# Reordered loads, transpositions and low-rank products in the two feed-forwards of a ViT tower

## The edit

`ffn`: loads 0 and 1 are issued first; from then on the load of chunk t+2 goes in front of the store of chunk t-1 and waits for chunk t's residual alone. The transpositions of chunk t+1 go behind up(t, 2), and their third part is copied by ScalarE one slice later. `lowc` of chunk t-1 is transposed in slice 0 of chunk t, into the free half of bank `X[1]`. GpSimd's split and residual are three instructions of 192 elements.
`expert_ffn`: the same order of loads and transpositions; the split moves from VectorE (behind fp32 transpositions) to GpSimd (ahead of nine 16-bit ones); the three residual sums on VectorE become one; the fetch of `places` (used by attention 1) moves from the start of the stage to the end of its chunk 0.
`route`, `expert_ffn`, attention 1: rows of the sorted tensors are 192 elements wide, so the second load per chunk in `route` and the second store in `expert_ffn` are gone.

```diff
+def run_loads(eng, n, body):
+    body(0, 0, n > 2, False)
+    pairs = max(0, (n - 3) // 2)
+    if pairs:
+        with eng.Fori(0, pairs) as pair:
+            body(pair * 2 + 1, 1, True, True)
+            body(pair * 2 + 2, 0, True, True)
+    for t in range(2 * pairs + 1, n + 1):
+        body(t, t % 2, t + 2 < n, True)
...
@@ ffn @@
-    FRONT = 3
-    LOWT = 5
+    FRONT = 2
-    lowT_bank = G[:, 0:CHUNK // 2].bitcast(F16)
+    lowT_bank = halves_of(X[1], 1)
...
                 if front:
-                    wait(sp, xres_ready, t)
-                    load(t + 1, j)
+                    sp.wait_ge(xres_ready, t + 1)
+                    load(t + 2, i)
                 if tail:
                     sp.wait_ge(h_ready, CT * t)
                     sp.dma_start(tok_view(dst_d, t - 1), hout[j][:, :, :]).then_inc(stored[j], 16)
             load(0, 0)
-            run(sp, body)
+            load(1, 1)
+            run_loads(sp, NC, body)
...
             def transposes(t, i):
                 pe.wait_ge(xsp_ready, t + 1)
                 wait(pe, xs_ready, 2 * t)
+                wait(pe, lowT_ready, t - 1)
...
+                    if n == 0 and tail:
+                        low_transposes(t - 1)
                     if n == 0 and core:
                         gate_products(t, i)
-                    if n == LOWT:
-                        pe.wait_ge(gate_step, GS * (t + 1))
-                        for c in range(CT):
-                            ins = nc.tensor.transpose(lowT_bank[0:3 * LR, c * P:c * P + P], lowc[:, c, :], ident16[:, :])
-                        ins.then_inc(lowT_done, 1)
...
@@ ffn, ScalarE @@
+                    if n == 0 and tail:
+                        low_transposed(t - 1, j)
                     if n == 0:
                         act.wait_ge(gate_done, t + 1)
...
                     if n == FRONT and front:
-                        transposed(t + 1, j)
-                    if n == LOWT:
-                        act.wait_ge(lowT_done, t + 1)
-                        nc.scalar.activation(lowT[i][:, :], lowT_bank[0:3 * LR, :], ACT.Copy).then_inc(lowT_ready, 1)
+                        first_parts(t + 1, j)
+                    if n == FRONT + 1 and front:
+                        third_part(t + 1, j)
...
@@ expert_ffn @@
-    FRONT = 3
+    FRONT = 2
...
             def transposes(t, i):
-                pe.wait_ge(loaded[i], loads_until(t, i))
-                for a in range(2):
-                    wait(pe, xl_ready, 2 * (t - 1) + a + 1)
+                pe.wait_ge(xsp_ready, t + 1)
+                wait(pe, xs_ready, 2 * t)
+                for m in range(3):
                     for c in range(CT):
-                        ins = nc.tensor.transpose(X[a][:, c * P:c * P + P], xtok[i][:, c, a * EA:a * EA + P],
-                                                  ident[:, :])
-                    ins.then_inc(xT_done, 1)
+                        ins = nc.tensor.transpose(halves_of(X[m // 2], m % 2)[:, c * P:c * P + P],
+                                                  xsp[:, c, m * P:m * P + P], ident16[:, :])
+                    if m:
+                        ins.then_inc(xT_done, 1)
...
+                    if isinstance(t, int) and t == 0 and n == SL - 1:
+                        load_places()
...
+            def split(t, i):
+                pool.wait_ge(loaded[i], loads_until(t, i))
+                wait(pool, xT_done, 2 * t)
+                pool.tensor_tensor(settle[:, 1:2], settle[:, 0:1], settle[:, 0:1], ALU.add)
+                pool.tensor_copy(xsp[:, :, 0:E], xtok[i][:, :, :]).then_inc(xhi_ready, 1)
+                pool.wait_ge(xhi_ready, t + 1)
+                pool.tensor_tensor(xsp[:, :, E:2 * P], xtok[i][:, :, EA:E], xsp[:, :, EA:E], ALU.subtract)
+                pool.tensor_tensor(xsp[:, :, 2 * P:3 * P], xtok[i][:, :, 0:EA], xsp[:, :, 0:EA],
+                                   ALU.subtract).then_inc(xsp_ready, 1)
...
             def body(t, i, front, core, tail):
+                j = 1 - i
+                if front:
+                    split(t + 1, j)
                 if tail:
                     pool.wait_ge(st_ready, NS * t)
                     pool.tensor_tensor(rstd[:, :], ve[:, :], mhalf[:, :], ALU.pow).then_inc(rstd_ready, 1)
+                if front:
+                    residual(t + 1, j)
```

More of the change, by code:

```diff
@@ L167, in attention @@
     n_ = lambda s: f"a{layer}_{s}"
-    xtok = [sb(n_(f"xtok{i}"), [P, 2, 256 if not L0 else E], F32) for i in range(2)]
+    xtok = [sb(n_(f"xtok{i}"), [P, 2, E], F32) for i in range(2)]
     xsp = sb(n_("xsp"), [P, 2, 2 * E], F16)
@@ L988, in body, with low_transposes @@
                         down(d[0], i if n >= LAG else j, d[1])
+                    if n == 0 and tail:
+                        low_transposes(t - 1)
                     if n == 0 and core:
                         gate_products(t, i)
-                    if n == LOWT:
-                        pe.wait_ge(gate_step, GS * (t + 1))
-                        for c in range(CT):
-                            ins = nc.tensor.transpose(lowT_bank[0:3 * LR, c * P:c * P + P], lowc[:, c, :], ident16[:, :])
-                        ins.then_inc(lowT_done, 1)
+            def low_transposes(t):
+                pe.wait_ge(gate_step, GS * (t + 1))
+                for c in range(CT):
+                    ins = nc.tensor.transpose(lowT_bank[0:3 * LR, c * P:c * P + P], lowc[:, c, :], ident16[:, :])
+                ins.then_inc(lowT_done, 1)
             def gate_products(t, i):
-                wait(pe, lowT_ready, t)
+                wait(pe, low_ready, t)
+                wait(pe, gate_step, GS * (t - 1) + 1 if isinstance(t, int) else GS * t - (GS - 1))
                 for c in range(CT):
@@ L1022, in body @@
                 j = 1 - i
-                if not core:
-                    return
-                for n in range(SL):
+                for n in range(SL if core else 1):
+                    if not core:
+                        low_transposed(t - 1, j)
+                        return
                     act.wait_ge(up_done, t * SL + n + 1)
@@ L1051, in hidden_free @@
                     act.wait_ge(down_done, t * (KD - 1) + n - (1 if n < 2 else 2))
-            transposed(0, 0)
+            first_parts(0, 0)
+            third_part(0, 0)
             run(act, body)
@@ L1178, in split @@
                 pool.wait_ge(xhi_ready, t + 1)
-                pool.tensor_tensor(xsp[:, :, E:2 * E], xtok[i][:, :, :], xsp[:, :, 0:E], ALU.subtract).then_inc(xsp_ready, 1)
+                for c in range(CT):
+                    ins = pool.tensor_tensor(xsp[:, c, E:2 * E], xtok[i][:, c, :], xsp[:, c, 0:E], ALU.subtract)
+                ins.then_inc(xsp_ready, 1)
             def residual(t, i):
                 wait(pool, y_read, t - 1)
-                pool.tensor_tensor(xres[i][:, :, :], xtok[i][:, :, :],
-                                   W["b2"][:, 0:1, :].broadcast_to([P, CT, E]), ALU.add).then_inc(xres_ready, 1)
+                for c in range(CT):
+                    ins = pool.tensor_tensor(xres[i][:, c, :], xtok[i][:, c, :], W["b2"][:, 0, :], ALU.add)
+                ins.then_inc(xres_ready, 1)
             pool.wait_ge(const_ready, 1)
@@ L1221, in route @@
     tri, ones = sb(n_("tri"), [P, P], F16), sb(n_("ones"), [P, P], F16)
-    xtok = [sb(n_(f"xtok{i}"), [P, CT, 256], F32) for i in range(RING)]
+    xtok = [sb(n_(f"xtok{i}"), [P, CT, E], F32) for i in range(RING)]
     xT = [sb(n_(f"xT{i}"), [P, 2, CHUNK], F32) for i in range(2)]
@@ L1442, in _, with expert_ffn @@
                 pool.wait_ge(scattered[i], 16 * CT * len(range(i, NC, RING)))
-def expert_ffn(nc, NC, NB, src_d, dst_d, place_d, places, W, table, ident, sem, sb, pb):
+def expert_ffn(nc, NC, NB, src_d, dst_d, place_d, places, W, table, ident16, sem, sb, pb):
     LAG = 2
-    FRONT = 3
+    FRONT = 2
     SL = KD
@@ L1451, in expert_ffn @@
     w1h, w1l, w2h, w2l = W["w1h"], W["w1l"], W["w2h"], W["w2l"]
-    xtok = [sb(n_(f"xtok{i}"), [P, CT, 256], F32) for i in range(2)]
-    xh = [sb(n_(f"xh{i}"), [P, 2, CHUNK], F16) for i in range(2)]
-    xl = [sb(n_(f"xl{i}"), [P, CHUNK], F16) for i in range(2)]
+    xtok = [sb(n_(f"xtok{i}"), [P, CT, E], F32) for i in range(2)]
+    xsp = sb(n_("xsp"), [P, CT, 2 * E], F16)
+    xs = [sb(n_(f"xs{i}"), [P, 3, CHUNK], F16) for i in range(2)]
+    settle = sb(n_("settle"), [1, 2], F32)
     hid = [sb(n_(f"hid{i}"), [P, CHUNK], F32) for i in range(2)]
@@ L1466, in expert_ffn @@
     U = [pb(n_(f"U{i}"), [P, CHUNK], F32) for i in range(2)]
-    Y = [pb(n_(f"Y{i}"), [P, E], F32) for i in range(CT)]
-    X = [pb(n_(f"X{i}"), [P, CHUNK], F32) for i in range(2)]
+    Y = pb(n_("Y"), [P, CT, 512], F32)
+    X = [pb(n_(f"X{i}"), [P, 512], F32) for i in range(2)]
     loaded = [sem(n_(f"loaded{i}")) for i in range(2)]
@@ L1473, in expert_ffn @@
     xT_done = sem(n_("xT_done"))
-    xh_ready = sem(n_("xh_ready"))
-    xl_ready = sem(n_("xl_ready"))
+    xhi_ready = sem(n_("xhi_ready"))
```

(112 more changed lines are left out.)

38 lines of the change are left out of this document (12 added, 26 removed).

## The program it belongs to

```python
h = tok(x)                                          # patch embedding
h = layernorm(h + attention0(h))
# feed-forward 0: 4 experts, each token takes the one with the largest gate
top = argmax(h @ Wg + bg)
h = layernorm(h + (gelu(h @ W1[top] + b1[top]) @ W2[top] + b2[top]))
h = layernorm(h + attention1(concat(h, sc_token)))  # 196 more keys per image
# feed-forward 1: dense 192 -> 768 -> 192, plus 3 low-rank experts (rank 8), best 2
dense = gelu(h @ w1 + b1) @ w2 + b2
comb  = top2(softmax(h @ router_w + router_b))      # renormalized weights
low   = sum over e of comb[e] * (gelu(h @ w_down[e]) @ w_up[e])
h = layernorm(h + dense + low)
```

## Where the time went without the edit

| what | before |
|---|---|
| time, median of 3 | 3470.93 us (3469.05 to 3471.44) |
| the profiled execution | 3467.32 us, its span 3465.5 us |
| TensorE busy, share of the span | 3027.3 us, 87% |
| VectorE, ScalarE, GpSimd busy | 2422.3, 2166.8, 1763.0 us |
| mean granted TensorE clock | 0.932 of full speed |
| loads of `x_xtok` issued, first to last | 1228.1 to 1617.5 us (36) |
| loads of `f_xtok` issued, first to last | 3011.6 to 3433.2 us (33) |

### Its profile

One profiled execution on the slowest core, in us unless ns is written; L12 is line 12 of the kernel. 1 busy time (PEld: TensorE's weight loads), 2 busy tenths in 40 slices (PEclk: granted clock), 3 DMA queues, 4 the chain that ended last, 5 costly groups with the idle time before them and its releaser, 6 DMA issues. The chain is left out here.

```text
span 3465.5 us, 117972 instructions
## 1 busy us (share of the span) xinstructions
PE 3027.3 (87%) x42770; PEld 2282.7 (66%) x42771; DVE 2422.3 (70%) x5813; ACT 2166.8 (63%) x3891; POOL 1763.0 (51%) x2405
## 2 busy tenths in 40 slices
PE   5999999999996869998688888888888888688887
PEld 4777777777766857776466666666666666466665
DVE  3777777777764546666577777777777777466666
ACT  3777777777762246665366666666666666566665
POOL 2666666666655712222355555555555555444454
PEclk9999999999995589999799999999999999899999
DMA  2111111111116632222000000000000000011111
GB/s 80 49 49 52 45 51 52 44 52 52 44 33 203 205 85 70 68 72 69 12 22 17 16 16 18 19 16 16 16 20 16 16 16 20 20 41 41 48 41 45
DMA packets 170906, 162.16 MB, mean 47 GB/s; under 512 B 57726, under 2 KB 153057, under 8 KB 170689
## 3 DMA queue, kind: packets, MB, share of 16 engines
q1 hardware_dynamic: 143198, 134.91, 13.3%
q0 software_dynamic: 14992, 25.98, 2.4%
q10 hardware_dynamic: 12627, 0.05, 0.2%
HBM read 101.78 MB, written 59.13 MB: 46 GB/s over the span
## 5 line engine op out<-in xcount | busy, mean ns | idle before, releaser
L675 DVE TENSOR_REDUCE a_nmax<-a_F 69x2 f16<-69x786 f32 (+3 forms) x1152 | 1104.6, 979 | 352.8 <-PE a_F L485 200.7
L583 ACT ACTIVATE a_p<-a_S 128x788 f32<-128x788 f32 (+2 forms) x1152 | 884.9, 821 | 243.9 <-PE a_S L441 236.2
L395 PE MATMUL a_F<-a_xs,sb_attn_hi 128*128 128x197 f16 x2313 | 419.7, 266 | 12.3 <-DVE a_nmax L675 5.4
L736 POOL TENSOR_TENSOR a_settle<-a_settle 1x1 f32<-1x1 f32 x577 | 106.5, 185 | 634.7 <-DVE a_otok L689 253.5
L456 PE MATMUL a_F<-a_p,a_v 128*32 128x197 f32 (+1 forms) x6144 | 361.1, 351 | 0.2 <-DVE a_xtok L642 0.2
L395 PE MATMUL a_F<-a_xs,sb_attn_lo 128*128 128x197 f16 x1542 | 354.1, 264 | 0.0
L485 PE MATMUL a_F<-a_kq 32*128 32x197 f16 (+1 forms) x1536 | 210.3, 269 | 92.9 <-DVE a_nmax L675 62.0
L395 PEld LDWEIGHTS a_F<-a_xs,sb_attn_hi 128*128 128x128 f16 x2313 | 234.0, 103 | 67.4 <-issue 30.3
L809 POOL TENSOR_SCALAR a_h<-a_r,a_mv,a_rstd 128x192 f32<-128x192 f32 (+1 forms) x256 | 256.4, 1002 | 0.1
L797 POOL TENSOR_TENSOR a_xres<-a_xtok,sb_bo 128x384 f32<-128x384 f32 x128 | 128.5, 1004 | 246.3 <-DVE a_r L696 246.3
L485 PEld LDWEIGHTS a_F<-a_kq 32*128 32x128 f16 (+1 forms) x1536 | 82.1, 99 | 254.2 <-DVE a_nmax L675 134.8
(11 more groups left out here) (245 smaller groups left out, 8735.3 us busy)
## 6 DMA issues: line engine op xcount, KB each, us to landing
a_patch<-xp SPq DMA_DIRECT2D x64, 591.0 KB, 3.8
x_xtok<-grouped SPq DMA_DIRECT2D x36, 384.0 KB
h<-a_h SPq DMA_DIRECT2D x128, 96.0 KB
grouped<-x_h SPq DMA_DIRECT2D x36, 288.0 KB, 2.3
rt_xtok<-h SPq DMA_DIRECT2D x33, 288.0 KB, 4.2
f_xtok<-h SPq DMA_DIRECT2D x33, 288.0 KB, 3.0
out<-f_h SPq DMA_DIRECT2D x33, 288.0 KB, 2.4
rt_raw<-w SPq DMA_DIRECT2D x18, 384.0 KB, 4.1
```

Source lines behind the costliest of these rows:

```text
L395: ins = nc.tensor.matmul(out, l, rr, start=n == 0, stop=n == len(pairs) - 1, skip_group_check=True)
L583: ins = nc.scalar.activation(probs[(k * U + idx) % SETS][kt][0:m, :, :], S[0:m, :, kt * NT:kt * NT + NT], ACT.Exp, scale=scale)
L675: ins = nc.vector.tensor_reduce(out=dst, in_=src, op=ALU.max, axis=AX.X, negate=True)
```

## On the chip

The edit saved 2.2% of the run time.

The kernel became faster: 3394.28 us (median of 4, 3394.22 to 3398.22) against 3469.99 us of the kernel before on the same chip, ratio 0.9782, 95% interval 0.977 to 0.9795. That is 75.7 us less; the forecast was 97 us less (3374 us, range 3340 to 3415 us). The profiled execution took 3398.22 us, its span is 3396.1 us.

The account below looks back on a forecast made before the run. TensorE was taken to set the pace in both feed-forwards, so only its idle time could be won: 60 us dense, 27 expert, 10 for the expert start and routing, about 97 us, giving 3374 us, 8 in 10 between 3340 and 3415.

Parts of the forecast that it names:

- Dense stage, 60 us forecast: Dense feed-forward: 1.8 of 2.0 us TensorE idle time taken per chunk, 33 x 1.8, about 60 us.
- three waits of one chunk: Dense chunk, TensorE waits: split of next tokens 1.09 us, low-rank activations 0.68 us, residual sum 0.23 us.
- Expert stage, 27 us forecast for its chunks: Expert feed-forward: 0.85 us won per chunk, ScalarE may keep some: 36 x 0.75, about 27 us.
- 5 us for its start: Expert stage's start, where the second load is held while the places are fetched: may give 5 us.
- The term of the load's wait: Expert chunk: TensorE's wait for the load, 0.65 us, goes.
- The 0.20 us for cheaper transpositions: Expert chunk: nine 16-bit transpositions take 0.67 us against 0.87 us for six fp32 ones.
- GpSimd has room for the split: Expert stage: GpSimd, busy 45.6 of 200 us, has room to take the split.
- The strongest way to the other side: GpSimd's split and ScalarE's copies become the new wait; each of 69 chunks 0.4 us longer, about 3499 us.
- Route, 5 us forecast: Routing stage: narrower rows may give another 5 us.

Follow-up runs that it names:

- the light GpSimd: The kernel after, with GpSimd's low halves and residual made for two columns of each 192 only, in both feed-forwards: 3357.32 us.

## Review

### Why the prediction was right or wrong

**The main cause.** Of the 69.4 us between the two profiles 55.8 lie in the dense feed-forward: 453.9 to 398.1 us, 13.39 to 11.63 us a chunk. They need two parts of the change together, the load order and the later low-rank transpositions. The load order alone, put into the kernel before, made the dense stage 34.2 us slower (488.1 us); the later low-rank transpositions alone 3.6 us slower (457.5 us); the whole change without the later low-rank transpositions took 461.5 us there. (The two parts without the earlier token transpositions and the cut GpSimd instructions were not run, so what those add to the 55.8 us is open.) The loads in front of the stores end TensorE's wait for the split, 1.09 us a chunk, but they also move GpSimd's split to where VectorE makes the low-rank activations, which with the load order alone are then 2.3 us late for the last slice: while GpSimd works, two of VectorE's instructions in front of them take 1.16 and 1.24 us instead of 0.73 and 0.16 us. The slice more that the transpositions in the next chunk give takes up nearly all of that lateness: 0.40 us of waiting is left. The other way round, the later transpositions without the load order only lengthen the wait for the split, from 1.09 to 2.08 us.

**Dense stage, 60 us forecast, 55.8 measured: right in size, wrong in its making.** The forecast took three waits of one chunk as three terms, each removed by its own part of the change, and added them. The runs show that they are not terms: removed singly they give less than nothing. Of the three, the wait for the split went, the one for the low-rank activations fell from 0.68 to 0.40 us, and the one for the residual sum stayed at 0.23 us, although the token transpositions stand in front of the product that waits for it. In sum TensorE's idle time fell from 2.14 to 0.62 us a chunk (32.0 of 200 us at 13.39 us, 10.7 of 200 us at 11.63 us), and its busy time by 0.24 us. The forecast had closed 1.8 us of idle time; 1.52 us closed, and the busy time that made up the rest stood in no term. So the near hit of 60 and 55.8 us is in part luck.

**Expert stage, 27 us forecast for its chunks and 5 us for its start, 11.5 measured for the whole: the term that was mis-sized.** This is nearly all of the 21 us by which the forecast was off. The chunk fell by 0.41 us, not by 0.75 us. It had been read as 10.5 us from 19 chunks in a stretch of 200 us; the starts of one instruction per chunk give 11.04 us, since a stretch can show one chunk's work more than it holds. That touches no term of the sum. The term of the load's wait held: with the load order alone the chunk fell by 0.85 us. The 0.20 us for cheaper transpositions are not seen: TensorE was busy 10.08 us a chunk with the load order alone and fp32 transpositions (197.84 of 200 us at 10.19 us), 10.15 us in the kernel after (190.95 of 200 us at 10.63 us). The step that failed is that GpSimd has room for the split. Its time did have room, with 45.6 of 200 us busy. But while it runs, VectorE's instructions take longer: the normalization 837 ns each instead of 374 ns, which delays the low half of the hidden values behind it, and TensorE's down product and ScalarE's gelu wait for that. Here is that path in one chunk of the kernel after, as a timeline:

```profile
1446.62 0.51 POOL L1733 TENSOR_TENSOR x_settle<-x_settle 1x1 f32<-1x1 f32 x1
1447.01 2.36 DVE L1692 TENSOR_SCALAR x_h<-x_acc,x_mv,x_rstd 128x192 f32<-128x192 f32 x3
1447.08 0.65 POOL L1734 CAST x_xsp<-x_xtok 128x576 f16<-128x576 f32 x1
...
1448.32 0.93 POOL L1737 TENSOR_TENSOR x_xsp<-x_xtok,x_xsp 128x384 f16<-128x384 f32 x1
...
1449.28 1.01 DVE L1684 TENSOR_TENSOR x_hl<-x_hid,x_hh 128x384 f16<-128x384 f32 x2
...
1449.98 0.26 PE L1592 MATMUL x_Y<-sb_w_hi,x_hh 128*128 x1 [0.28 <-DVE x_hl L1684]
1450.03 0.58 ACT L1649 ACTIVATE x_hid<-x_U,sb_b 128x384 f32<-128x384 f32 x1 [0.44 <-DVE x_hl L1684]
```

With the load order alone the expert stage took 397.0 us. So everything else that was done to it (the split on GpSimd, 16-bit transpositions, one residual sum, the later fetch, narrow rows) cost 20.4 us of the 31.9 that the order had won. With about half of GpSimd's work left out (its low halves and its residual, 90.0 to 41.6 of 200 us busy) the stage took 407.5 us, which puts up to 9.9 of the 20.4 us down to the stretched VectorE; with the transpositions one slice later it took 421.7 us, so putting them back wins nothing; with the fetch of the places put back at the start it took 413.2 us. Of the rest, some 0.2 us a chunk (7 us in all) stand where the loop over pairs of chunks turns: TensorE stands 0.60 us there in every second chunk, in the kernel after and with the light GpSimd alike, and 0.24 us with the load order alone. What makes that turn longer is open.

**The strongest way to the other side** named GpSimd's split and ScalarE's copies as a new wait. The first is what happened, by way of VectorE and not by a late split: the token transpositions never wait for it in the steady part. It was priced as a loss of everything, and it was a loss of part. Of the second no wait is seen in the steady part: at the one place where the profile names ScalarE, the turn of the loop, the gelu that TensorE needs had ended some 1.5 us before TensorE came to stand.

**The start of the expert stage, 5 us forecast, nothing won.** The step that failed took the second load to be held up while the places are fetched. In the kernel before, the tokens of the second and third chunk were transposed at 1242.0 and 1252.6 us without a wait; TensorE waited 3.1 us for those of the fourth, at 1265.9 us, whose load was issued only at 1260.7 us, behind a store. That wait is gone in the kernel after, but with the fetch behind chunk 0 ScalarE stands for 5.1 us and TensorE for 2.8 us instead. The two waits of TensorE, in the kernel before and in the kernel after:

```profile
1265.89 1.54 PE L1564 MATMUL x_X<-sb_ident,x_xtok 128*128 128x128 f32 x6 [3.14 <-DMA x_xtok<-grouped]
```

```profile
1247.01 0.66 PE L1578 MATMUL x_U<-x_xs,sb_w_hi 128*128 128x384 f16 x3 [2.76 <-ACT x_hid L1649]
```

With the fetch put back the whole took 3392.5 us against 3394.3, no difference that these runs can tell.

**Route, 5 us forecast, 6.7 measured:** right. It took 172.7 to 176.8 us in the three kernels with wide rows and 165.2 to 167.1 us in the five with narrow ones; the narrow rows were not run by themselves.

### What to carry to other kernels

Waits of one engine inside one loop are seldom terms of a sum: a load made earlier moves every engine's work after it, so test the parts singly before believing any of them; here each of two parts alone gained nothing in the dense stage, and the whole change, which needs both, 56 us. When work is moved to an engine with free time, ask what its neighbour does in those microseconds: here, while GpSimd worked, VectorE's instructions took up to nearly eight times as long (0.156 to 1.235 us). Where one part of a change wins and another gives back, the total hides both, so compare by stage and by chunk.

### What the runs showed of the hardware

**VectorE under GpSimd.** An instruction on 9 elements per partition with two inputs in SBUF took 156 ns with GpSimd idle and 1235 ns (median of 33) when, with the load order alone, it met GpSimd's subtraction of 576 elements, which takes 1.3 to 1.6 us. In the kernel after it took 750 ns, but there it met GpSimd's cast (0.65 us), so the figure doesn't show what cutting the subtraction is worth. Two instructions that met the cut subtraction, three of 192 elements, took 0.49 and 0.45 us instead of 0.26 and 0.23 us. The fp32 normalization (SBUF to SBUF, scalar operands) went from 374 to 837 ns, the hidden values' low half from 0.56 to 1.16 us where it met GpSimd's cast with the load order alone. The statistics took 344 ns (median) both with GpSimd idle and in the kernel before, where 87 of the 99 in the dense stage met GpSimd's subtraction. The residual sum that reads PSUM kept its 758 ns, but it met no GpSimd work except the power (1.8 us), beside which the hidden values' low half kept its 0.55 us too; so it shows nothing of the kind. All this shows as busy time of VectorE, not as a wait: a mean duration that grows while the shape stays the same is how to see it. The Trainium skill, page "SBUF — State Buffer", section "Who interferes with whom", says that VectorE and GpSimd share a pair of ports which one instruction holds from start to end, and that an instruction of VectorE with two SBUF inputs, or one in a two-port mode, which `tensor_scalar` can enter, contends with GpSimd, one with a single SBUF input otherwise not. This case's traces agree with it: the instructions with two SBUF inputs and the `tensor_scalar` grew (156 to 1235 ns, 374 to 837 ns), the statistics, with one SBUF input, did not.

**The granted clock after a wait.** In the dense stretch the granted clock was 1.00, the upper of its two levels (2.4 GHz), in the kernel before, with 1.1 and 0.7 us of waiting in two places of each chunk, and after. Its mean was 0.94, 0.96 and 0.97, some of the time at the lower level (1.2 GHz), in the three kernels in which TensorE waited 2.1 to 2.3 us in one place of each chunk. With the load order alone TensorE's busy time per chunk was 11.8 us (163.07 of 200 us at 14.51 us a chunk) against 11.2 us before, so that a part of its loss seems to have come in this way; no run holds the clock apart from the wait.
